# Own tiles measured and dotted on raw x by VectorE, GpSimd's centring taken over by ScalarE, in a graph attention layer

**Profiler page.** How to read it: one execution, slowest core, us unless ns; L and a number is a source line. 1 busy time by engine, 2 the same in 40 slices (tenths; PEclk the granted TensorE clock), 3 DMA queues, 4 the chain that set the end, 5 groups by cost and what they waited for, 6 DMA issues and landing times.

```text
span 199.2 us, 4693 instructions; the slowest of 8 cores (198.3 to 199.2 us)
## 1 busy us (share of the span) xinstructions
PE 193.1 (97%) x1710; PEld 171.9 (86%) x1710; DVE 166.5 (84%) x488; ACT 159.5 (80%) x366; POOL 23.7 (12%) x23
## 2 busy tenths in 40 slices
PE   8998999999999999999999999999999999999991
PEld 8997888888888888888888888888888888888871
DVE  0599989999999999999999999999999966015564
ACT  2788789898999999999999999999999800036653
POOL 1031922030300200030003000300210000000000
PEclk9999999999999999999999999999999999999998
DMA  5999999999999988986997689777550000000112
GB/s 123 213 355 328 401 298 327 314 337 329 306 280 296 336 283 270 294 303 235 308 314 263 253 290 313 266 271 247 211 211 5 0 0 3 0 0 30 53 53 79
DMA packets 7941, 43.80 MB, mean 220 GB/s; under 512 B 880, under 2 KB 1904, under 8 KB 3184
## 3 DMA queue, kind: packets, MB, share of 16 engines
q1 hardware_dynamic: 7776, 43.26, 66.3%
q10 hardware_dynamic: 144, 0.26, 0.5%
HBM read 42.47 MB, written 1.05 MB: 218 GB/s over the span
## 4 chain that ended last, share of the span: by engine, by line
PE 85%; DVE 7%; DMA 3%; issue 1%; ACT 1%; SPq 1%; DVEq 0%; ACTq 0%
PE acc L1069 28%; PE acc L1073 27%; PE acc L1071 27%; DMA x_own<-x_own_pairs 3%; DVE dot_out L718 3%; DVE arena L778 1%; PE acc L1102 1%; DVE arena L766 1%; DVE out_rows_sb L921 1%; SPq L388 1%; PE acc L1111 1%; PE acc L1114 1%; PE acc L1118 1%; DVE stats L678 0%; DVE x_plus L915 0%
## 5 line engine op out<-in xcount | busy, mean ns | idle before, releaser
L1069 PE MATMUL acc<-arena 128*128 128x257 f16 x512 | 139.1, 273 | 1.0 <-DVE arena L778 1.0
L1073 PE MATMUL acc<-arena 128*128 128x257 f16 x512 | 139.0, 273 | 0.0
L1071 PE MATMUL acc<-arena 128*128 128x257 f16 x512 | 137.5, 273 | 0.0
L778 DVE SCALAR_TENSOR_TENSOR arena<-r_bc,u_word,arena 128x1024 f32<-128x1024 f32 (+1 forms) x65 | 82.1, 1263 | 3.2 <-PE acc L1073 2.9
L475 ACT ACTIVATE arena<-arena 128x1024 bf16<-128x1024 int32 x64 | 66.4, 1042 | 0.0
L1069 PEld LDWEIGHTS acc<-arena 128*128 128x128 f16 x512 | 50.1, 98 | 7.9 <-DVE arena L778 1.8
L1073 PEld LDWEIGHTS acc<-arena 128*128 128x128 f16 x512 | 50.1, 98 | 6.2
L1071 PEld LDWEIGHTS acc<-arena 128*128 128x128 f16 x512 | 50.1, 98 | 6.2
L526 ACT ACTIVATE arena<-arena,value_scale 128x256 f16<-128x256 f32 x64 | 30.0, 495 | 2.9 <-DVE value_scale L747 2.8
L766 DVE SCALAR_TENSOR_TENSOR arena<-arena,value_scale 128x256 f16<-128x256 f32 x64 | 30.1, 481 | 0.7 <-ACT arena L526 0.7
L452 POOL TENSOR_TENSOR rstd<-var_eps,neg_half 128x8 f32<-128x8 f32 (+1 forms) x9 | 15.6, 1738 | 113.8 <-DVE var_eps L707 109.9
(11 more groups left out here) (73 smaller groups left out, 103.0 us busy)
## 6 DMA issues: line engine op xcount, KB each, us to landing
arena<-adj_columns SPq DMA_DIRECT2D x31, 1024.0 KB, 7.8
arena<-x_nodes SPq DMA_DIRECT2D x6, 1024.0 KB, 10.3
x_own<-x_own_pairs SPq DMA_DIRECT2D x4, 256.0 KB, 5.9
arena<-adj_columns SPq DMA_DIRECT2D x2, 512.0 KB, 9.3
arena<-x_nodes SPq DMA_DIRECT2D x2, 512.0 KB, 12.9
out_rows<-out_rows_sb SPq DMA_DIRECT2D x8, 128.0 KB, 1.7
score_sb<-w_columns_attn ACTq DMA_DIRECT2D x1, 258.0 KB, 5.6
w_sb<-w_rows SPq DMA_DIRECT2D x1, 256.0 KB, 8.0
```

The costliest lines, as they stand in the source:

```text
L778: nc.vector.scalar_tensor_tensor(out=word[:, j % WORD_RING, rows], in0=r_bc[:, rows], scalar=u_word[:, j:j + 1], in1=mask[:, j % MASK_RING ...
L1069: nc.tensor.matmul(sums, high, value_high, start=(j == 0), stop=False)
L1071: last = nc.tensor.matmul(sums, high, value_rest, start=False, stop=False)
L1073: last = nc.tensor.matmul(sums, rest, value_high, start=False, stop=(j == TILES - 1))
```

**Starting point.**

- device time, three executions: 201.68 us median (201.62 to 202.21)
- the profiled execution, span on its slowest core: 199.2 us (198.3 to 199.2 over the cores); its device time is not listed apart
- granted TensorE clock, mean of the dies: 0.999 and 0.997
- TensorE busy: 193.1 us, 97%
- VectorE busy: 166.5 us, 84%
- ScalarE busy: 159.5 us, 80%
- GpSimd busy: 23.7 us, 12%
- TensorE waiting for weights (L778), all: 1.0 us in 2 waits, the longest 0.8
- spacing of the accumulating products: 0.11 us
- ScalarE, four centrings back to back (L509): 1.71 us
- GpSimd, one centring (L447): 1.79 us, four in all
- ScalarE, one mask (L475), back to back: 0.95 us (three took 2.93)

**Task.**

```python
h = jnp.maximum(_layernorm(x, axis=-1), 0.0)      # x: 8192 x 256
x = x + gnn(adj, h, W, attn)

def gnn(adjacency, features, W, attn):
    h = features @ W
    s1 = h @ attn[:256, 0]
    s2 = h @ attn[256:, 0]
    e = leaky_relu(s1[:, None] + s2[None, :], negative_slope=0.2)
    e = jnp.where(adjacency > 0, e, -9e15)
    attention = softmax(e, axis=1)
    return elu(attention @ h)
```

**Change tried.** VectorE measures own tiles 0 to 3, 6 and 7, ScalarE 4 and 5 (before: ScalarE 0 and 1). The dots of the first two groups read x itself as max(x, mean) times the vector; the missing term, minus the mean times the sum of the vector, is added once for a set of tiles, and ScalarE makes the two sums. The own tiles 4 to 7 are centred later, in slots of their own. GpSimd's four centrings of the second group go to ScalarE. Warm-up products of TensorE are 13 and 22 instead of 15 and 26, tile 2 is added in two phases as tile 1 was, and several slots move. The parts in which scores are finished stay four tiles for the first two groups and eight from the third.

```diff
+OWN_BY_ACT = (4, 5)
+SPLIT = 2
 ACT_OUTS = 6
-NORM_STEPS = 2
 PACK_STEPS = 3
-WARM_FIRST, WARM_SECOND, WARM_THIRD = 15, 26, 5
+WARM_FIRST, WARM_SECOND, WARM_THIRD = 13, 22, 5
...
-            norms = (2, 2, 3, 4)[p] if p < 4 else (p - 1) * NORM_STEPS
+            norms = 3 if p < 2 else p + 2 if p < 2 * SPLIT else 2 * p - 2 * SPLIT + 3
             return p * PACK_STEPS + norms
...
-        VALUES_FIRST = ((0,), (1, 2), (3,), (4,), (5,), (6,), (7,), ())
+        FIRST_STEPS = 2
+
+
+        VALUES_FIRST = tuple((k,) for k in range(GROUP))
         VALUES_IN = ((0, 1), (2,), (3,), (4,), (5,), (6,), (7,), ())
-        HIGHS_IN = (((),) * GROUP,) + (((0, 1, 2), (3,), (), (4, 5), (6,), (7,), (), ()),) \
-            + (((0, 1, 2), (3,), (4,), (5,), (6,), (7,), (), ()),) * (GROUPS - 2)
+        HIGHS_IN = (((),) * GROUP,) + (((0, 1, 2), (3,), (), (4, 5), (6,), (7,), (), ()),) * (SPLIT - 1) \
+            + (((0, 1, 2), (3,), (4,), (5,), (6,), (7,), (), ()),) * (GROUPS - SPLIT)
         HIGHS_FIRST = ((), (4, 5), (6,), (7,), (), (), (), ())
-        ACT_SQUARES_FIRST = ((), (0, 1), (2, 3), (), (), (), (), ())
+        OWN_CENTRED_IN = ((6,), (), (7,), (), (), (), (), ())
+        NEXT_CENTRED_IN = ((), (), (), (), (), (0, 1), (2, 3), ())
+        SECOND_MEASURED_IN = ((), (0, 1), (2, 3), (), (), (), (), ())
         CENTRED_SECOND = ((), (4, 5, 6, 7)) + ((),) * (GROUP - 2)
         ACT_MEASURED_IN = (((),) * GROUP, ((), (), (0, 1), (2, 3), (), (), (), ())) \
             + (((0,), (1,), (2,), (3,), (), (), (), ()),) * (GROUPS - 2)
-        MEASURED_IN = (((),) * GROUP, ((), (), (4, 5), (6, 7), (), (), (), ())) \
-            + (((4,), (5,), (6,), (7,), (), (), (), ()),) * (GROUPS - 2)
-        OWN_DOTTED_BEFORE, OWN_DOTTED_AT = (4, 5), (6, 7)
-        SCORED_AT, PACK_AT, NORM_FIRST_AT, SCORED_FIRST_AT = 1, 3, 5, 6
-        SCORED_SECOND_AT, PACK_SECOND_AT = 2, 3
-        CENTRED_IN = ((), (), (), (0, 1), (2, 3), (4, 5), (6, 7), ())
-        DOTTED_LAST = (2, 3)
+        MEASURED_IN = (((),) * GROUP,) * (SPLIT - 1) + (((), (4,), (5,), (6, 7), (), (), (), ()),) \
+            + (((4,), (5,), (6,), (7,), (), (), (), ()),) * (GROUPS - SPLIT)
+        OWN_DOTTED_BEFORE, OWN_DOTTED_AT = (4,), (5, 6, 7)
+        SCORED_AT, PACK_AT, NORM_FIRST_AT, SCORED_FIRST_AT = 2, 3, 6, 7
+        SCORED_SECOND_AT, PACK_SECOND_AT, DOT_FIRST_AT = 2, 3, 5
+        CENTRED_IN = (((), (), (), (0, 1), (2, 3), (), (), ()),) * (SPLIT - 1) \
+            + (((), (), (), (0, 1), (2, 3), (4, 5), (6, 7), ()),) * (GROUPS - SPLIT + 1)
         DOTTED_SECOND = ((), (), (4, 5, 6, 7)) + ((),) * (GROUP - 3)
-        DOTTED_IN = (((), (), (), (), (), (0, 1), (), ()),) \
-            + (((), (), (), (), (0, 1), (2, 3), (4, 5), (6, 7)),) * (GROUPS - 1)
+        DOTTED_IN = (((), (), (), (), (), (0, 1), (2, 3), ()),) \
+            + (((), (), (), (), (0, 1), (2, 3), (), ()),) * (SPLIT - 2) \
+            + (((), (), (), (), (0, 1), (2, 3), (4, 5), (6, 7)),) * (GROUPS - SPLIT + 1)
...
-                    sync.wait_ge(second_centred, GROUP // 2)
+                    sync.wait_ge(s2_dotted, 2 * GROUP)
                 if n - X_RING >= 1:
-                    sync.wait_ge(centred_ready, (n - X_RING + 1) * GROUP - GROUP // 2)
+                    sync.wait_ge(centred_ready, (n - X_RING + 1) * GROUP)
...
-            def centre_second(k):
-                pool.wait_ge(act_mean_ready, act_measured(1) + k + 1)
-                j = GROUP + k
-                pool.tensor_scalar(centred[:, 1, k, :], x_tile(j), neg_mean[:, j:j + 1], 0.0, ALU.add, ALU.max) \
-                    .then_inc(second_centred, 1)
-
             def root(first, end, step):
                 pool.wait_ge(chain_step, step)
                 pool.tensor_tensor(rstd[:, first:end], var_eps[:, first:end], neg_half[:, 0:end - first], ALU.pow) \
                     .then_inc(rstd_ready, 1)
 
-            root(0, GROUP, NORM_STEPS)
-            pool.wait_ge(r_word_ready, 2)
-            for k in range(GROUP // 2):
-                centre_second(k)
-            root(*PARTS[2], chain_normed(2))
-            root(*PARTS[3], chain_normed(3))
-            for n in range(2, GROUPS):
-                root(n * GROUP, (n + 1) * GROUP, chain_before(n) + NORM_STEPS)
+            root(0, GROUP, chain_normed(0))
+            for p in range(2, len(PARTS)):
+                root(*PARTS[p], chain_normed(p))
...
-                if k < BY_ACT[n]:
+                if n == 0:
+                    if k in OWN_BY_ACT:
+                        act.wait_ge(act_mean_ready, OWN_BY_ACT.index(k) + 1)
+                    else:
+                        act.wait_ge(mean_ready, 1 if k < GROUP // 2 else 2)
+                elif k < BY_ACT[n]:
                     act.wait_ge(act_mean_ready, act_measured(n) + k + 1)
-                elif n == 0:
-                    act.wait_ge(mean_ready, (k - BY_ACT[0]) // 2 + 1)
                 elif k == BY_ACT[n]:
...
+            def sum_wa():
+                act.wait_ge(wa_done, 1)
+                nc.scalar.activation(wa_out[:, :], ps_wa[0], ACT.Copy, accum_out=wa_sum[:, 0:1]).then_inc(wa_ready, 1)
+
             def keep_wa():
                 act.wait_ge(wa_done, 2)
-                nc.scalar.activation(wa_bc[:, :], ps_wa[1], ACT.Copy).then_inc(wa_ready, 1)
+                nc.scalar.activation(wa_bc[:, :], ps_wa[1], ACT.Copy, accum_out=wa_sum[:, 1:2]).then_inc(wa_ready, 1)
...
+            sum_wa()
+            for i in range(BY_ACT[0]):
+                mean_by_act(0, i)
+            for i in range(BY_ACT[0]):
+                squares_by_act(0, i)
+            keep_wa()
+            for k in range(GROUP // 2):
                 centre(0, k)
-            keep_wa()
-            make_mask(0)
             act.wait_ge(const_ready, 6)
             act.wait_ge(s1_ready, 1)
             nc.scalar.activation(r_own[:, :], s1_own[:, :], ACT.Exp, bias=ln_weight[:, 0:1], scale=SLOPE - 1.0) \
                 .then_inc(r_exp_ready, 1)
+            make_mask(0)
+            keep_r(0)
+            exps(0)
+            keep_r(1)
+            value_high(0, 0)
             make_mask(1)
-            exps(0)
-            keep_r(0)
-            value_high(0, 0)
-            keep_r(1)
             value_high(0, 1)
+            centre(0, 4)
+            make_mask(2)
             value_high(0, 2)
+            make_mask(3)
+            value_high(0, 3)
+            centre(0, 5)
             mean_by_act(1, 0)
-            make_mask(2)
-            value_high(0, 3)
             mean_by_act(1, 1)
-            make_mask(3)
-            mean_by_act(1, 2)
             exps(1)
-            mean_by_act(1, 3)
 
...
+                        for i in OWN_CENTRED_IN[k]:
+                            centre(0, i)
                         for i in HIGHS_FIRST[k]:
                             value_high(0, i)
-                        for i in ACT_SQUARES_FIRST[k]:
-                            squares_by_act(1, i)
+                        for i in NEXT_CENTRED_IN[k]:
+                            centre(1, i)
                         if k == SCORED_FIRST_AT:
                             exps(2)
                         make_mask(j + MASK_LEAD)
+                        for i in SECOND_MEASURED_IN[k]:
+                            if i > 1:
+                                mean_by_act(1, i)
+                        for i in SECOND_MEASURED_IN[k]:
+                            squares_by_act(1, i)
                         continue
...
+            def positive_means(first, end, measured):
+
+                dve.wait_ge(act_mean_ready, measured)
+                nc.vector.tensor_scalar(mean_var[:, first:end, 0], neg_mean[:, first:end], -1.0, None, ALU.mult) \
+                    .then_inc(positive_ready, 1)
+
+            def first_norm_steps():
+
+                dve.wait_ge(aggregated, FIRST_STEPS)
+                dve.wait_ge(act_squares_ready, BY_ACT[0])
+                nc.vector.tensor_scalar(var_eps[:, 0:4], mean_var[:, 0:4, 1], LN_EPS, None, ALU.add) \
+                    .then_inc(chain_step, 1)
+                nc.vector.tensor_scalar(var_eps[:, 4:6], sum_sq[:, 4:6], 1.0 / F, LN_EPS, ALU.mult, ALU.add) \
+                    .then_inc(chain_step, 1)
+                nc.vector.tensor_scalar(var_eps[:, 6:8], mean_var[:, 6:8, 1], LN_EPS, None, ALU.add) \
+                    .then_inc(chain_step, 1)
 
...
-                if n == 1 and k < GROUP // 2:
-                    dve.wait_ge(second_centred, k + 1)
-                else:
-                    dve.wait_ge(centred_ready, j + 1 - (GROUP // 2 if n > 0 else 0))
+                if n < 2:
+                    nc.vector.scalar_tensor_tensor(out=dot_out[:, place, :], in0=x_tile(j),
+                                                   scalar=mean_var[:, j, 0:1], in1=wa, op0=ALU.max, op1=ALU.mult,
+                                                   accum_out=raw[:, j:j + 1]).then_inc(dotted, 1)
+                    return
+                dve.wait_ge(centred_ready, j + 1)
```

(155 more changed lines are left out.)

2 lines of the change are left out of this document (removed).

**Predicted.** It took TensorE as the limit after its first product, at 2.64 us a tile, with everything before that serial. Tile 9 starting 0.7 us later, unrecovered, gave 201.7 + 0.7 = 202.4 us, 8 times in 10 between 200.8 and 203.2.

**Outcome.** Run time went up by 1.6%.

| | before | after |
|---|---|---|
| device time, median of four | 201.91 us | 205.14 us |
| ratio of after to before | | 1.0163 (1.0134 to 1.0191) |
| span of the profiled execution | 199.2 us | 203.2 us |
| mean granted TensorE clock of the dies | 0.999, 0.997 | 0.999, 0.997 |
| TensorE busy | 193.1 us | 191.7 us |

What follows compares the result with a forecast made beforehand.

Steps and rivals of the forecast that it cites:

- ScalarE's longer queue delays the third exponentials: ScalarE ahead of tiles 8 and 9: exponentials end near 36.8 instead of 34.4 us, weights slip by about 2 us.
- starts 0.4 us sooner: ScalarE at the r exponential: its queue from there begins 0.4 us sooner, offsetting part of 5.3 us of added work.
- ScalarE absorbs 2.55 us of its 5.3 us of new work: ScalarE up to the third exponentials: 1.85 us idle before tile 4 and about 0.7 us of shorter waits take up work.
- The first product 0.6 us sooner: Serial start: fewer warm-up products and dots moved away bring TensorE's first product about 0.6 us sooner, near 17.2 us.
- Nothing behind recovers that: TensorE after tile 9: it starts that tile 0.7 us later, and this stays to the end: 201.7 + 0.7 = 202.4 us.
- Warm-up products: TensorE's start: r's word was ready at 14.38 us, its transposes began at 14.83 behind warm-up products; six are dropped.
- the way to a faster kernel: Masks and measurements: ScalarE absorbs more, the 0.6 to 0.8 us start gain stays, 201.0 us; over 0.3% faster 0.28.

**Why the prediction was wrong.**

The main cause of the outcome, 1.6% slower (201.91 to 205.14 us), is that VectorE comes later to the weights of tile 8, the block that TensorE multiplies for the first tile of the second group, by 3.87 us on the slowest core, and has no room to catch up before tile 15, where TensorE has used up what was made ahead. On the way there VectorE waited 3.22 us for results of ScalarE, where it had waited 0.53, and it started its first weights 0.93 us later. With the centrings of own tiles 4 to 7 moved back ahead, four centrings of the second group back on GpSimd and two means moved forward, the kernel fell from 1.63% to 0.59% above the one before, and with the dots' per-row operand also replaced by a constant to 0.10% (-0.14 to 0.35%). About two thirds of the loss is thus the order and amount of ScalarE's work as VectorE meets it, about one third the longer dots.

The prediction said slower, 202.4 us between 200.8 and 203.2; the time lies above that range. Two terms of its sum failed. The start was to give back 0.6 us and cost 0.9, and behind tile 9 nothing was to be added, where TensorE's gaps at tiles 11, 13 and 15 grew from 0.19 to 1.64 us, 1.45 more. Each is a miss of about 1.5 us. Its steps:

- **ScalarE's longer queue delays the third exponentials (those of tiles 8 to 11), and the weights of tiles 8 and 9 with them.** The mechanism was right: with the four centrings of the second group back on GpSimd, VectorE's wait for these exponentials fell from 1.64 to 0.16 us. It forecast 36.8 us for their end and 1.7 us of waiting at the two tiles; measured were 38.5 us and 1.74 us of gaps. That the second number came out is luck: the exponentials were 1.7 us later than forecast, but TensorE's first product was 1.5 us later than forecast too.
- **ScalarE "starts 0.4 us sooner".** This failed, and makes 1.2 of those 1.7 us: ScalarE's r exponential came 0.8 us later, at 14.39 instead of 13.60 us.
- **ScalarE absorbs 2.55 us of its 5.3 us of new work in idle time and shorter waits.** It absorbed 1.95 us (from the r exponential to the end of the third exponentials it took 24.1 instead of 20.8 us). What was overlooked is that ScalarE stops at the second exponentials (tiles 4 to 7) for VectorE's scores. The change puts the weights of tile 2 (1.2 us) and three longer dots in front of those scores, where two dots stood, and adds a shift operation; with the later start they came at 24.04 instead of 21.00 us, 3 us later. From there to the third exponentials ScalarE worked 13.4 us without a gap, against 9.8 us of work before (11.62 us less the 1.85 idle). With the own centrings put back alone the kernel was only 0.3 us faster, within the noise, since ScalarE then stood 1.16 us at that point.
- **The first product 0.6 us sooner.** This failed: it came later on every core but one, by 0.9 us on the slowest core (17.82 to 18.74) and by 0.6 on the median of the cores. Two dots were taken out from behind the last own pair of tiles, but VectorE had only 0.19 us idle ahead of that pair. The two dots took 0.80 us there, and their means and a slightly later landing of x 0.3 us more, so it began to measure the pair at 9.90 instead of 8.98 us. On the slowest core of either profile, before and then after:

```profile
8.98 0.75 DVE L678 BATCH_NORM_STATS2 stats<-x_own 128x6 f32<-128x256 f32 x2 [0.19 <-DMA x_own<-x_own_pairs]
```

```profile
9.90 0.75 DVE L696 BATCH_NORM_STATS2 stats<-x_own 128x6 f32<-128x256 f32 x2
```

  The dots were sized at 0.35 us and measured 0.40, and a shift operation of 0.26 us came before r. From measuring the last pair to s1, the scores that r is made of, it took 4.22 us against 4.36: a gain of 0.14, not 0.7. With the constant in the dots the kernel was 0.9 us faster, and the first product came 0.8 us sooner on the median of the cores. On cores where x landed early, the two early dots waited for ScalarE's sum of the score vector, a dependence that did not exist before. VectorE of one such core (core 1) after the change:

```profile
7.27 0.17 DVE L705 TENSOR_SCALAR neg_mean<-mean_var 128x4 f32<-128x4 f32 x1
8.47 0.48 DVE L749 SCALAR_TENSOR_TENSOR dot_out<-x_own,mean_var,acc 128x256 bf16<-128x256 f32 x1 [1.04 <-ACT wa_out L537]
...
9.28 0.75 DVE L696 BATCH_NORM_STATS2 stats<-x_own 128x6 f32<-128x256 f32 x2
```

- **The wait for the means.** It was not in the sum. The dots on x need the positive means of four tiles of the second group, of which ScalarE takes the last two only between the tiles of the first group, where before it took them ahead of its loop: 1.58 us of VectorE's time. With those two means moved forward, in the kernel that had both sets of centrings back already, the time fell by 0.9 us.
- **"Nothing behind recovers that": 0.7 us at tile 9 is all.** The first half was right and the second wrong. The sum stopped at tile 9 and took TensorE's wait there for the loss, but the weights of the tiles behind were late by VectorE's whole slip, and TensorE waited again at tiles 11, 13 and 15. Tile 15 had no margin before (0.19 us of waiting), so what counts is the slip of VectorE there, 3.95 us, whatever TensorE had lost at tile 9. In eight kernels, from the one before to the changed one, the span was the start of tile 15's weights plus 142.6 us.
- **Warm-up products.** That they stood ahead of the transposes on the slowest core was right, and so was that fewer of them free TensorE: it stood 1.1 us waiting for r. It gained nothing, since r came later.

That the tuned slots of the masks would absorb ScalarE's work, which the prediction named as the way to a faster kernel, did not happen: ScalarE was idle 0.36 us at the second exponentials and not at all from there to the third.

**What to carry to other kernels.**

Where two engines run ahead of a third, look for the place at which the lead is smallest (here tile 15, with a gap of 0.19 us before the change) and sum the slip of the feeding engine up to it; a wait of the fed engine at an earlier place is only a part of that. A queue in program order stands still at every result that it waits for. In this kernel work taken off it ahead of such a point only lengthened the standstill (0.36 to 1.16 us), while 1.7 us of work taken off behind it shortened VectorE's wait by 1.5 us: find these points before moving an operation. And when an operation is moved into idle time, measure that the idle time is there on the slowest core and that the operands are, too: two dots of 0.8 us, moved ahead of a landing that had left 0.19 us of idle time, helped to start the work behind it 0.9 us later and shortened that work by 0.14 us.

**What the runs showed of the hardware.**

- A VectorE scalar_tensor_tensor with accumulation over 256 fp32 columns lets the next one start 0.40 us later with a per-row first scalar and 0.34 us later with a constant, all else equal. The prediction had taken 0.35 for both. Where in the instruction the 0.06 us go was not tried.
- With four centrings put back on GpSimd, VectorE waited 1.5 us less for ScalarE and came only 0.9 us earlier to tile 8's weights. Three of its instructions beside GpSimd's centrings ran longer by 0.55 us together: one of 1.28 us took 1.49, and two small ones of 128x4 took 0.36 and 0.37 instead of 0.22 and 0.15. Another of 1.28 us beside the same centrings kept its time.
